# Row pick in a top-k memory layer: three 864-element VectorE operations written as sixteen fused 54-element ones with accumulators

**Profiler page.** The page is one execution under the profiler, slowest core; times in us unless marked ns, Lnnn a source line. Parts: engine busy times, 40 slices in busy tenths (PEclk is TensorE's granted clock), DMA queues, the critical chain, the costliest instruction groups (busy, mean ns, idle before and its releaser), DMA issues.

```text
span 10704.9 us, 113170 instructions
## 1 busy us (share of the span) xinstructions
PE 7510.4 (70%) x29040; PEld 5732.6 (54%) x29040; DVE 5506.8 (51%) x23698; ACT 4098.3 (38%) x12195; POOL 8057.5 (75%) x8202
## 2 busy tenths in 40 slices
PE   6776767677676776767767677676766767667666
PEld 4555555555555555555555455455555555555444
DVE  5555554555545555455554555545554555555543
ACT  3433433344343433433334334333433334334322
POOL 3777777777777777777777777777777777777777
PEclk7888888888888888888888888888888888888878
DMA  2333333333333333333333333333333333333333
GB/s 76 102 103 109 103 108 103 103 107 103 108 103 108 101 102 109 103 109 103 102 109 103 109 103 102 108 103 108 103 102 108 103 107 102 103 108 104 103 103 98
DMA packets 421129, 1111.26 MB, mean 104 GB/s; under 512 B 132627, under 2 KB 149523, under 8 KB 420116
## 3 DMA queue, kind: packets, MB, share of 16 engines
q0 software_dynamic: 393216, 1074.27, 35.2%
q1 hardware_dynamic: 27284, 29.64, 0.9%
HBM read 1099.19 MB, written 4.19 MB: 103 GB/s over the span
## 4 chain that ended last, share of the span: by engine, by line
POOL 67%; issue 22%; PE 6%; DVE 2%; ACT 1%; DMA 1%; POOLq 1%; SPq 0%; DVEq 0%; ACTq 0%
POOL rows L289 67%; PE bank L422 3%; DMA rows<-table,row_i 1%; PE bank L435 1%; PE bank L400 0%; ACT diag L619 0%; POOLq L286 0%; PE bank L368 0%; ACT L610 0%; PE bank L339 0%; ACT prob L632 0%; DVE yb L965 0%; PE bank L358 0%; PE bank L438 0%; DVE nrow L949 0%
## 5 line engine op out<-in xcount | busy, mean ns | idle before, releaser
L289 POOL DMA_INDIRECT rows<-table,row_i x8192 | 8056.2, 983 | 2629.3 <-issue 2613.2
L422 PE MATMUL bank<-rows,diag 128*128 128x256 f32 x16384 | 4647.1, 450 | 2067.9 <-DMA rows<-table,row_i 1965.3
L422 PEld LDWEIGHTS bank<-rows,diag 128*128 128x128 f32 x16384 | 3750.4, 232 | 2937.2 <-issue 2079.6
L619 ACT ACTIVATE diag<-ident,wgt 128x128 f32<-128x128 f32 x8192 | 2441.5, 389 | 3.4 <-DVE wgt L943 3.4
L625 ACT ACTIVATE kv<-bank 128x256 f32<-128x256 f32 x512 | 196.1, 383 | 4995.2 <-PE bank L422 4995.2
L883 DVE MAX8 half<-bank 128x8 f32<-128x128 f32 x1024 | 254.0, 289 | 2518.2 <-PE bank L410 2506.7
L435 PE MATMUL bank<-kT,qT 128*128 128x128 f32 (+3 forms) x1024 | 443.2, 520 | 170.7 <-DVE kT L961 170.7
L929 DVE TENSOR_TENSOR pick<-iota,pos 128x864 f32<-128x864 f32 x512 | 542.5, 1060 | 17.6
L932 DVE TENSOR_TENSOR pick<-pick,cand 128x864 f32<-128x864 f32 x512 | 542.2, 1059 | 17.8
L935 DVE TENSOR_REDUCE row_f<-pick 128x16 f32<-128x864 f32 x512 | 539.1, 1053 | 17.8
L632 ACT ACTIVATE prob<-bank,nrow 128x128 f32<-128x128 f32 (+3 forms) x512 | 270.1, 527 | 665.1 <-DVE nrow L949 665.1
(11 more groups left out here) (130 smaller groups left out, 7880.6 us busy)
## 6 DMA issues: line engine op xcount, KB each, us to landing
rows<-table,row_i POOLq DMA_INDIRECT x8192, 2.8
adj_sb<-adjT SPq DMA_DIRECT2D x16, 1024.0 KB
xb<-x_in SPq DMA_DIRECT2D x16, 256.0 KB, 2.9
out<-yb SPq DMA_DIRECT2D x15, 256.0 KB, 3.0
w_sb<-w SPq DMA_DIRECT2D x2, 1024.0 KB
rows<-wpkT SPq DMA_DIRECT2D x1, 512.0 KB
rows<-keysT SPq DMA_DIRECT2D x1, 512.0 KB
wq_sb<-wq SPq DMA_DIRECT2D x1, 512.0 KB
```

Source lines behind the costliest of these rows:

```text
L289: pool.indirect_dma_start(rows[:, GROUP * ring + k, :], None, table, bass.IndirectOffsetOnAxis(ap=row_i[:, par, t, GROUP * g + k:GROUP * g ...
L422: last = mm(kv_ps[:, 0:2 * D], diag[:, t % 2, k, :], rows[:, slot, :], start=(k == 0), stop=(k == TOPK - 1))
L619: last = A(diag[:, t % 2, k, :], ident[:, :], ACT.Copy, scale=wgt[:, par, t, k:k + 1])
```

**Timings so far.**

| | before |
|---|---|
| median of 3 runs | 10707.14 us |
| span of the profiled execution | 10704.9 us |
| PE busy | 7510.4 us (70%) |
| DVE busy | 5506.8 us (51%), 23698 instructions |
| ACT busy | 4098.3 us (38%) |
| POOL busy | 8057.5 us (75%), 8202 instructions |
| chain that ended last | POOL rows L289 67%, issue 22%, PE 6%, DVE 2% |
| DVE TENSOR_REDUCE, L935 | x512, 539.1 us busy, 1053 ns each |

**Computes.**

```python
q = (x @ Wq_pk).reshape(b, n, P, HEADS, DIM_KEY).transpose(2, 0, 1, 3, 4)
sim = jnp.einsum('pbnhd,pkhd->pbnhk', q, pk_keys)
scores, idx = jax.lax.top_k(sim, PK_TOPK)            # 16 of 128, for each half
index = (idx[0][..., :, None] + idx[1][..., None, :] * NUM_KEYS).reshape(b, n, HEADS, 256)
score = (scores[0][..., :, None] + scores[1][..., None, :]).reshape(b, n, HEADS, 256)
final_scores, pk_idx = jax.lax.top_k(score, FINAL_TOPK)
final_indices = jnp.take_along_axis(index, pk_idx, axis=-1)
...
k = jnp.einsum('bnhk,bnhkd->bnhd', softmax(final_scores), keys_table[ind])
v = jnp.einsum('bnhk,bnhkd->bnhd', softmax(final_scores), values_table[ind])
# causal attention of q = (x @ Wq) / sqrt(128) over k and v, then @ Wo
```

**Modification.** The comparison, the product and the sum are done for one of the 16 positions at a time: a SCALAR_TENSOR_TENSOR compares the 54 column numbers with the position, a per-partition scalar, multiplies with the 54 row numbers, and its accumulator gives the sum. The sixteen do not wait for one another; the wait for the last of them stays ahead of the conversion to integers. The tile `pick` is still written, and no other part of the kernel is touched.

```diff
-                shape = [P, TOPK, NC]
-                c = mark(V.tensor_tensor(pick[:, :, :], iota[:, :].unsqueeze(1).to_broadcast(shape),
-                                         pos[:, :].unsqueeze(2).to_broadcast(shape), ALU.is_equal))
-                after(c)
-                c = mark(V.tensor_tensor(pick[:, :, :], pick[:, :, :],
-                                         cand[:, 1, :].unsqueeze(1).to_broadcast(shape), ALU.mult))
-                after(c)
-                c = mark(V.tensor_reduce(row_f[:, :], pick[:, :, :], AX.X, ALU.add))
+                for k in range(TOPK):
+                    c = mark(V.scalar_tensor_tensor(
+                        pick[:, k, :], iota[:, :], pos[:, k:k + 1], cand[:, 1, :], ALU.is_equal, ALU.mult,
+                        accum_out=row_f[:, k:k + 1]))
                 after(c)
                 V.tensor_copy(row_i[:, par, t, :], row_f[:, :]).then_inc(row_ready, 1)
```

**Estimate beforehand.** The prediction took GpSimd's 8192 gathers to bound the kernel: 10707 us, less 268 us of stretch from the pick, plus 35 us of holds in the new form, gave 10474 us, leaned to 10460 us, range 10400 to 10570 us.

**After the run.** Change in run time: -2.4%.

The kernel takes 10448.05 us (four runs, 10443.21 to 10448.69), against 10710.65 us for the kernel before beside it (four runs, 10703.01 to 10715.32; the 10707.14 us given further up is the median of the first three). The ratio is 0.9755, with a 95% interval of 0.9741 to 0.9769: 2.45% faster. The profiled execution has a span of 10441.2 us at a mean granted TensorE clock of 0.856, against 10704.9 us at 0.851.

The account below looks back on a forecast made before the run.

Parts of the forecast that it names:

- main mechanism: GpSimd's gathers bound the kernel; the pick's two 864-element TENSOR_TENSORs hold gathers, and short fused operations would hold them only briefly.
- VectorE's own time is off the path: VectorE, busy 51% of the span, decides nothing: about 3.3 us against 2.4 to 4 us in a unit of some 20 us.
- The stretch: Gathers averaging 983 ns against a median of 946 ns: 303 us over 8192 gathers, 0.59 us in a unit.
- The sum: 10707 - 268 + 35 = 10474 us: kernel before, less the pick's stretch, plus holds by the new form.
- leaned lower: From 10474 to 10460 us, since the row of four 512-element SCALAR_TENSOR_TENSORs showed no hold at all.
- Held once each: In the pick, the two 864-element TENSOR_TENSORs, comparison and product, are what holds gathers, once each.
- why the new form would hold so little: A gather beside four back-to-back 512-element SCALAR_TENSOR_TENSORs was not stretched, so fused operations hold at most one short operation's rest; 0.03 us allowed.
- The other side: The train of sixteen, without waits between, holds the gather to its end: 1080 us more, 11790 us; slower had chance 0.06.

Follow-up runs that it names:

- The broken-up train of 32 operations: Against the kernel before: comparison and product each cut into sixteen TENSOR_TENSORs of 54, a one-column memset behind each, reduction kept; 10433.78 us, ratio 0.9750.
- the dense train: Against the kernel before: comparison and product each cut into sixteen TENSOR_TENSORs of 54 elements, nothing between them, reduction kept; 11147.47 us, ratio 1.0415.
- the plain operations of 108 elements: Against the kernel before: comparison and product each cut into eight TENSOR_TENSORs of 108 elements, reduction kept; 10478.74 us, ratio 0.9795.

**Why the prediction was right in time and in its main mechanism, and where it was not.**

**What was measured.** The kernel became 2.45% faster, 10448.05 us against 10710.65 us; 10460 us was predicted, with 10400 to 10570 us around it.

**The main cause.** GpSimd's 8192 gathers bound the kernel, one behind the other. When a gather is 0.14 us old and VectorE is then in one of the pick's long operations, whose two tensor inputs both lie in SBUF, the gather waits until that operation ends. Before, the two operations of 1.06 us a unit did this to 446 gathers, for 262.0 us. Sixteen fused operations of 54 elements, started 0.20 us apart, held 434 gathers for 0.04 us each, 18.9 us in all. The gathers' busy time fell by 262.3 us and the span by 263.7 us; 262.0 - 18.9 = 243.1 us of it comes from the pick. With one input of each long operation moved to PSUM, and the operations as long as ever, the kernel took 10425.06 us. With the long operations kept in SBUF and only their kind changed to the fused one, it took 10704.19 us. The kernel keeps the row numbers of a gather in SBUF, and that the gather waits in order to read them is what fits these runs; it is not shown, as no run took them away from SBUF.

**Two inputs in SBUF.** The Trainium skill, page "SBUF — State Buffer", section "Who interferes with whom", says that a VectorE instruction with two SBUF inputs contends with a GpSimd instruction that reads SBUF. The traces agree: 409 of the 453 gathers that met the comparison waited for its end, and none of 455 did once one input lay in PSUM. The same section reports a probe in which tensor_tensor did not stall DMA, and infers that it leaves descriptor generation alone. For this gather the measurement differs: a TENSOR_TENSOR stretched one from 0.95 to 1.66 us.

**VectorE's own time is off the path.** This step of the prediction was right. The pick was guessed at 2.4 to 4 us in the new form, against 3.3 us in the old; it measured 3.24 us to the end of the last fused operation, and nothing of the span moved with it. The broken-up train of 32 operations kept VectorE busy for 6812.5 us against 5506.8 us and was among the fastest kernels, 10433.78 us.

**The stretch.** The prediction put the whole stretch of the gathers at 303 us, left 35 us of it to other operations, took off the rest, 268 us, and gave the new form 35 us (its own factors, 0.03 us x 2.5 gathers x 512 units, make 38 us). Measured, the pick's two operations held gathers for 262.0 us. The trains of the change were met 2.6 times a unit, as assumed, but held only a third of those gathers, for 18.9 us, so that this term was about 16 us too large. The operations outside the pick stretched gathers by 44.6 us before and 25.4 us after. That gain of 19 us stood in no term of the sum. The kernel's rhythm had shifted, and fewer gathers met the mask's TENSOR_SCALAR (23, not 30, for 13.3 us, not 28.5 us); why the rhythm fell that way is not shown.

**Luck in the number.** The sum gave 10474 us, 26 us above what was measured. The 10460 us predicted are only 12 us above it because the prediction leaned lower, on a row that seemed to show that the fused form holds no gather. That reading was wrong, as told below.

**Held once each.** The prediction said that both long operations hold gathers, once each. The comparison held 409 and the product only 37. A gather let go by the comparison ends 0.82 us after it and the next one starts 0.30 us later, when the product, 0.03 + 1.06 us behind the comparison's end, is just over. The sum used the two together and did not suffer from it.

**The step that was wrong: why the new form would hold so little.** The prediction read from one gather beside four 512-element SCALAR_TENSOR_TENSORs that the fused form hardly holds gathers. That gather started together with the third of them, and a gather that starts at most 0.04 us after such an operation passes. It was no chance draw: the mask's TENSOR_SCALAR just ahead had held the gather before it, and 30 of the 33 gathers that met these operations in the whole trace started within 0.01 us of one. Elsewhere in the same trace another operation of that form and length held 20 of the 22 gathers that met it, such as this one:

```profile
5547.36 0.68 DVE L819 SCALAR_TENSOR_TENSOR xb<-ex,xn 128x512 f32<-128x512 f32 x1
5547.44 1.43 POOL L289 DMA_INDIRECT rows<-table,row_i  x1 [0.30 <-issue]
```

Written as 864-element fused operations, the pick holds gathers just as its TENSOR_TENSORs do (10704.19 us). The form is no shield against a long operation. What helps is that the pieces are short, as long as they do not act as one.

**The other side was nearer than its chance said.** The prediction gave 11790 us to the case that a train of sixteen holds a gather to its end, and left it inside a chance of 0.06. Sixteen comparisons and sixteen products of 54 elements as plain two-tensor operations did just that: starts 0.127 us apart, 922 gathers held to the end of a train, 11147.47 us. One memset behind each brought 10433.78 us with starts 0.139 us apart. The fused operations stand 0.19 us apart even without their accumulators (10474.77 us; 0.20 us with them), and no gather was held past the end of the one that it had met. No row of the trace before had shown that it would come out this way.

**What stays open.** In the dense train most gathers that met one of the first seven operations passed or were let go soon, and from the ninth on none passed; why, the runs do not show. Nor do they settle whether the fused train lets gathers in by its form or by the wider distance: it does so without the accumulators too, but a fused train with starts 0.13 us apart did not come about. And the memset put something between two operations and also moved their starts 0.013 us apart; that so small a shift is too little to matter is argued from the plain operations of 108 elements, where gathers were held past an operation's end at a distance of 0.18 us.

**What to carry to other kernels.**

When indirect DMAs from GpSimd bound a kernel, look at the longest of them, not at their mean, and line them up with VectorE's operations: those that read two tensors from SBUF first, but the long ones with one SBUF input too, as the mask's TENSOR_SCALAR held all 30 gathers that met it. For an operation with two SBUF inputs, put one input into PSUM (10425 us here), or cut it into short pieces with something between them; a cut into short pieces that follow one another densely can cost more than it brings (11147 us). A single row that shows no collision proves little where the two engines keep a fixed rhythm: count all cases.

**What the runs showed that was not expected.**

- Short operations in a dense row act as one long one: 32 of 54 elements held gathers for 713 us, two of 864 for 262 us, at the same work.
- A memset of one column between two of them, 0.06 us each and some 0.013 us in the distance of starts, took that down to 2.1 us.
- The fused operation with a per-partition scalar starts every 0.189 us at 54 elements, the plain comparison every 0.127 us; the accumulator adds only 0.009 us to that distance although its read is shown as 0.08 us.
- The border is sharp: at both long operations before, the gathers that started at most 0.044 us after them all passed, and those that started 0.049 us or more after them were all held.
- There is a second place in a gather at which it can be held. Three of the gathers that the mask's TENSOR_SCALAR held in the trace before had started 0.12 us ahead of it and ended 0.12 us after it, where most of the others ended 0.82 us after it. The 44 gathers that had passed the comparison's start ran on beside it to their end without a stretch.
